# Edge attribute tiles transposed beside layer A and loaded transposed by the gated layer

## The diff under test

For every second group of layer A the changed kernel loads one attribute tile, transposes it on TensorE into bank 6 or 7, copies it on ScalarE into one of four buffers `attT`, and stores it to HBM (`turned`). Layer A's results of the second matrix use two banks (4 and 5) instead of four. Layer C loads the transposed tile straight into `attT`, without the transposes and the copy; the matmul with `Wa` now comes first of the three that make the logits. As its buffer is read by that matmul, the load of the next tile into it waits for the finished logits (`C["logits"]`) instead of the finished transposes (`C["edgeT"]`). Lines of a branch for irregular inputs, which does not run, are left out below.

```diff
--- before.py
+++ after.py
@@ -136,6 +136,7 @@
         x1 = nc.dram_tensor("x1", (N, D), F32, kind="Internal").ap()
         sums = nc.dram_tensor("sums", (N + P, D), F32, kind="Internal").ap()
         msgs = nc.dram_tensor("msgs", (E, D), F32, kind="Internal").ap()
+        turned = nc.dram_tensor("turned", (TILES * P, TILE), F32, kind="Internal").ap()
 
 
         consts = sb("consts", [P, CONST_COLS])
@@ -230,7 +231,7 @@
         norm1 = sb("norm1", [P, SLOTS, J, D])
         srcT = sb("srcT", [P, J, P])
         dstT = sb("dstT", [P, J, P])
-        attT = sb("attT", [P, J, P])
+        attT = [sb(f"attT{u}", [P, J, P]) for u in range(UNITS)]
         gate = sb("gate", [P, J, P])
         half_msg = sb("half_msg", [P, J, P])
         msgT = sb("msgT", [P, J, P])
@@ -268,14 +269,15 @@
                     "gathered": slot_sems(f"{name}_gathered"), "stored": slot_sems(f"{name}_stored")}
 
         GIN = "index built agg hT mm1 hid mm2 out"
-        A = {**layer_sems("a", GIN + " y"), "x": x, "w1": weights["W1a"], "b1": bias["b1a"], "w2": weights["W2a"], "norm": False, "any": False, "no": 0}
+        A = {**layer_sems("a", GIN + " y"), "x": x, "w1": weights["W1a"], "b1": bias["b1a"], "w2": weights["W2a"], "norm": False, "any": False, "no": 0, "banks": 2}
         B = {**layer_sems("b", GIN + " y stats chain normed"), "res": slot_sems("b_res", BODY),
-             "x": h1, "w1": weights["W1b"], "b1": bias["b1b"], "w2": weights["W2b"], "b2": brow_bf["b2b"], "norm": True, "any": False, "no": 1}
+             "x": h1, "w1": weights["W1b"], "b1": bias["b1b"], "w2": weights["W2b"], "b2": brow_bf["b2b"], "norm": True, "any": False, "no": 1, "banks": SLOTS}
         C = {"name": "c", **sems("c", "index built edgeT edges logits gatemm half msgT msgmm msg xT xTs sumT aggT w1 hid w2 y "
                                       "stats chain normed w wb y2 stats2 out"),
              "in": slot_sems("c_in", UNITS), "res": slot_sems("c_res", UNITS), "gathered": slot_sems("c_gathered", UNITS), "att": slot_sems("c_att", UNITS),
              "msgs": slot_sems("c_msgs", UNITS), "blocks": slot_sems("c_blocks"), "stored": slot_sems("c_stored"), "x": x1, "any": False, "no": 2}
 
+        T = {"rows": slot_sems("t_rows", UNITS), "stored": slot_sems("t_stored", UNITS), **sems("t", "turned copied")}
         A_any, B_any, C_any = ({**L, "any": True} for L in (A, B, C))
         G = sems("any", "filled zero turn index wide across same again repeats keep rows att summed old new scattered")
         s_any = sem("s_any")
@@ -324,6 +326,10 @@
 
         def member(pair, i):
             return (pair[0], 2 * pair[1] + i)
+
+        def turned_at(r, u, L):
+
+            return (r, u // 2) if L["no"] == 0 and not L["any"] and u % 2 == 1 else None
 
         def run_units(eng, step, lead, lag):
             first = max(1, -(-lag // UNITS))
@@ -639,7 +645,7 @@
                         if last := group_at(r, u, 3):
                             lr, lu = last
                             dve.wait_ge(L["mm2"], upto(lr, lu))
-                            v.tensor_tensor(xres[lu][:], by_j(banks[4 + lu % SLOTS]), b2a[:].to_broadcast([P, J, D]), ALU.add).then_inc(L["y"], 1)
+                            v.tensor_tensor(xres[lu][:], by_j(banks[4 + lu % L["banks"]]), b2a[:].to_broadcast([P, J, D]), ALU.add).then_inc(L["y"], 1)
                         return
 
 
@@ -825,15 +831,24 @@
                     if group := group_at(r, u, 2):
 
                         s = group[1] % 2
-                        acc = by_j(banks[4 + group[1] % SLOTS])
+                        acc = by_j(banks[4 + group[1] % L["banks"]])
                         pe.wait_ge(L["hid"], upto(*group))
-                        if before := group_at(r, u, 2 + SLOTS):
+                        if before := group_at(r, u, 2 + L["banks"]):
                             pe.wait_ge(L["y"], upto(*before))
                         if L["norm"]:
                             te.matmul(acc, ones_bf[:], L["b2"], start=True, stop=False)
                         for j in range(J):
                             last = te.matmul(acc[:, j, :], hid[s][:, j, :], L["w2"][:], start=not L["norm"], stop=(not L["norm"] or j == J - 1))
                         last.then_inc(L["mm2"], 1)
+                    if group_at(r, u, 0) and (tile := turned_at(r, u, L)):
+                        s = tile[1]
+                        pe.wait_ge(T["rows"][s], 16 * (tile[0] + 1))
+                        if not isinstance(r, int) or unit_number(*tile) >= 2:
+
+                            pe.wait_ge(T["copied"], unit_number(*tile) - 1)
+                        for j in range(J):
+                            ins = te.transpose(by_j(banks[6 + s % 2])[:, j, :], eatt[s][:, j, :], ident)
+                        ins.then_inc(T["turned"], 1)
                 run(pe, step, 0, 2)
 
             def step_c(C, r, u):
@@ -883,8 +898,7 @@
 
                     s = tile[1]
                     pe.wait_ge(C["gathered"][s], (tile[0] + 1) * (16 * 2 * J))
-                    pe.wait_ge(C["att"][s], (tile[0] + 1) * 16)
-                    for rows, b in ((esrc, 0), (eatt, 2), (edst, 1)):
+                    for rows, b in ((esrc, 0), (edst, 1)):
                         if b == 1 and (not isinstance(r, int) or unit_number(*tile) > 0):
 
                             pe.wait_ge(C["msg"], unit_number(*tile))
@@ -895,11 +909,11 @@
                     first_layer(member(pair, 0), 0)
                     nodes(member(pair, 1))
                 if tile:
-                    pe.wait_ge(C["edges"], unit_number(*tile) * 3 + 1)
-                    te.matmul(by_j(banks[3]), weights["Ws"][:], srcT[:], start=True, stop=False)
-                    pe.wait_ge(C["edges"], unit_number(*tile) * 3 + 2)
-                    te.matmul(by_j(banks[3]), weights["Wa"][:], attT[:], start=False, stop=False)
-                    pe.wait_ge(C["edges"], unit_number(*tile) * 3 + 3)
+                    pe.wait_ge(C["att"][tile[1]], (tile[0] + 1) * 16)
+                    te.matmul(by_j(banks[3]), weights["Wa"][:], attT[tile[1]][:], start=True, stop=False)
+                    pe.wait_ge(C["edges"], unit_number(*tile) * 2 + 1)
+                    te.matmul(by_j(banks[3]), weights["Ws"][:], srcT[:], start=False, stop=False)
+                    pe.wait_ge(C["edges"], unit_number(*tile) * 2 + 2)
                     te.matmul(by_j(banks[3]), weights["Wd"][:], dstT[:], start=False, stop=True).then_inc(C["logits"], 1)
                     te.matmul(by_j(banks[0]), weights["Wm"][:], srcT[:], start=True, stop=True).then_inc(C["gatemm"], 1)
                 if pair:
@@ -975,12 +989,18 @@
                         act.wait_ge(L["y"], upto(*group))
                         buffer_free(group, L)
                         a.activation(outt[group[1] % SLOTS][:], xres[group[1]][:], ACT.Relu).then_inc(L["out"], 1)
+                    if group_at(r, u, 0) and (tile := turned_at(r, u, L)):
+                        s = tile[1]
+                        act.wait_ge(T["turned"], unit_upto(*tile))
+                        if not isinstance(r, int) or r > 0:
+                            act.wait_ge(T["stored"][s], 16 * tile[0])
+                        a.copy(attT[s][:], by_j(banks[6 + s % 2])).then_inc(T["copied"], 1)
                 run(act, step, 0, 7 if L["norm"] else 4)
 
             def edge_gates(L):
                 with act.Fori(0, ROW) as t:
                     act.wait_ge(L["edgeT"], t + 1)
-                    for into, b in ((srcT, 0), (dstT, 1), (attT, 2)):
+                    for into, b in ((srcT, 0), (dstT, 1), (attT[0], 2)):
                         ins = a.copy(into[:, 0, 0:ROWS], banks[b][:, 0:ROWS])
                     ins.then_inc(L["edges"], 1)
                     act.wait_ge(L["gatemm"], t + 1)
@@ -1018,8 +1038,8 @@
                         ins.then_inc(C["normed"], 1)
 
                 if tile:
-                    for n, (into, b) in enumerate(((srcT, 0), (attT, 2), (dstT, 1))):
-                        act.wait_ge(C["edgeT"], unit_number(*tile) * 3 + n + 1)
+                    for n, (into, b) in enumerate(((srcT, 0), (dstT, 1))):
+                        act.wait_ge(C["edgeT"], unit_number(*tile) * 2 + n + 1)
                         a.copy(into[:], by_j(banks[b])).then_inc(C["edges"], 1)
                 if pair:
                     hidden(member(pair, 0), 0)
@@ -1185,8 +1205,20 @@
 
             def layer(L, load, ahead, target, lag):
 
+                def load_rows(tile):
+                    q, s = unit_number(*tile), tile[1]
+                    if not isinstance(tile[0], int) or q >= UNITS:
+                        sp.wait_ge(T["turned"], unit_upto(*tile) - UNITS)
+                    base = tile_base(q) if isinstance(tile[0], int) else q * TILE
+                    sp.dma_start(eatt[s][:], attr[bass.ds(base, TILE), :].rearrange("(p j) f -> p j f", j=J)).then_inc(T["rows"][s], 16)
+
                 def step(r, u):
                     load(L, group_at(r, u, -ahead))
```

(17 more changed lines are left out.)

## The program it belongs to

```python
def gin(x, W1, b1, W2, b2):                      # layers A and B
    agg = segment_sum(x[src], dst, 50000)
    return relu(relu((x + agg) @ W1 + b1) @ W2 + b2)

x = layernorm(x + gin(gin(x, *a), *b))
# layer C
logits = x[src] @ Ws + bs + x[dst] @ Wd + bd + edge_attr @ Wa + ba
msg = sigmoid(logits) * (x[src] @ Wm + bm)
agg = segment_sum(msg, dst, 50000)
h = silu(concatenate([x, agg], -1) @ W1 + b1)
upd = layernorm(x + h @ W2 + b2) * gamma + beta
out = layernorm(x + upd)
```

## The kernel as it stood

| what | us |
|---|---|
| median of 3 runs | 1455.69 (1454.93 to 1458.73) |
| the profiled execution: its own time | 1456.56 |
| its span | 1454.7 |
| TensorE matmul busy | 1298.0 (89%) |
| VectorE busy | 1143.7 (79%) |
| ScalarE busy | 883.9 (61%) |
| GpSimd busy | 923.7 (63%) |

### One profiled run, no edit

How to read it: one execution, slowest core, us unless ns; L and a number is a source line. 1 busy time by engine, 2 the same in 40 slices (tenths; PEclk the granted TensorE clock), 3 DMA queues, 4 the chain that set the end, 5 groups by cost and what they waited for, 6 DMA issues and landing times.

```text
span 1454.7 us, 32656 instructions
## 1 busy us (share of the span) xinstructions
PE 1298.0 (89%) x7761; PEld 1015.1 (70%) x7761; DVE 1143.7 (79%) x4244; ACT 883.9 (61%) x1864; POOL 923.7 (63%) x958
## 2 busy tenths in 40 slices
PE   1599999999789999999982899999999999999983
PEld 0487777777668787777762677777777777777762
DVE  5365665665559999999992299999999999999996
ACT  0133333333337777777783478877778888777865
POOL 5577777777477777777745777666666666666200
PEclk9999999999999999999995999999999999999996
DMA  5476666666478888888854566666666666666531
GB/s 78 129 214 206 203 204 205 203 204 206 146 233 247 267 274 266 273 266 269 267 186 124 176 185 204 207 210 206 205 207 193 206 199 197 205 205 206 163 127 64
DMA packets 208617, 292.20 MB, mean 201 GB/s; under 512 B 47242, under 2 KB 93136, under 8 KB 208566
## 3 DMA queue, kind: packets, MB, share of 16 engines
q1 hardware_dynamic: 165558, 229.09, 46.9%
q0 software_dynamic: 30400, 62.37, 17.8%
q10 hardware_dynamic: 12608, 0.20, 0.6%
HBM read 201.92 MB, written 89.60 MB: 200 GB/s over the span
## 4 chain that ended last, share of the span: by engine, by line
PE 44%; DVE 21%; issue 11%; DMA 11%; POOL 6%; ACT 4%; DVEq 1%; SPq 1%; ACTq 0%; POOLq 0%
PE bank L816 5%; DMA x<-outt 5%; PE bank L879 5%; DVE stats L532 5%; POOL xsrc L1066 4%; DMA xsrc<-in_x,index 4%; PE bank L868 4%; PE bank L835 4%; PE bank L854 4%; PE bank L824 3%; PE bank L913 3%; PE bank L892 3%; PE bank L819 2%; ACT outt L952 2%; DVE sel L525 2%
## 5 line engine op out<-in xcount | busy, mean ns | idle before, releaser
L952 ACT ACTIVATE outt<-ysum,off,rstd 128x128 f32<-128x128 f32 x784 | 322.4, 485 | 80.3 <-DMA x<-outt 66.9
L1066 POOL DMA_INDIRECT xsrc<-h,index x270 | 267.5, 991 | 95.6 <-issue 70.2
L1066 POOL DMA_INDIRECT xsrc<-in_x,index x270 | 256.2, 949 | 94.2 <-issue 70.1
L1066 POOL DMA_INDIRECT esrc<-x,index x196 | 188.1, 960 | 170.6 <-DVE index L516 88.1
L525 DVE TENSOR_SCALAR sel<-consts,dst_local 128x188 f32<-128x188 f32 (+6 forms) x1026 | 284.4, 317 | 0.6 <-issue 0.2
L816 PE MATMUL bank<-sel,xsrc 128*128 128x188 f32 (+6 forms) x1368 | 226.4, 305 | 51.8 <-DMA xsrc<-in_x,index 34.0
L816 PEld LDWEIGHTS bank<-sel,xsrc 128*128 128x128 f32 x1368 | 205.7, 192 | 59.8 <-issue 55.9
L1066 POOL DMA_INDIRECT edst<-x,index x196 | 193.6, 988 | 59.7 <-issue 59.7
L532 DVE BATCH_NORM_STATS2 stats<-ysum 128x6 f32<-128x256 f32 x588 | 222.5, 420 | 5.0
L967 ACT ACTIVATE hid<-bank,col_b1a 128x512 f32<-128x512 f32 x98 | 67.4, 688 | 229.5 <-PE bank L824 229.5
L636 DVE COPY hT<-bank 128x512 f32<-128x512 f32 x98 | 67.8, 692 | 137.7 <-PE bank L819 137.7
(11 more groups left out here) (134 smaller groups left out, 2476.3 us busy)
## 6 DMA issues: line engine op xcount, KB each, us to landing
xin<-in_x SPq DMA_DIRECT2D x98, 256.0 KB, 3.6
xin<-h SPq DMA_DIRECT2D x98, 256.0 KB, 3.3
xres<-in_x SPq DMA_DIRECT2D x98, 256.0 KB
xin<-x SPq DMA_DIRECT2D x98, 256.0 KB, 4.1
h<-outt SPq DMA_DIRECT2D x97, 256.0 KB
x<-outt SPq DMA_DIRECT2D x97, 256.0 KB
out_dram<-outt SPq DMA_DIRECT2D x97, 256.0 KB, 2.2
xsrc<-msgs SPq DMA_DIRECT2D x342, 64.0 KB
```

What stands on the lines that cost most here:

```text
L952: last = a.activation(outt[u % SLOTS][:, j, :], value[:, j, :], ACT.Identity, bias=ln["off"][:, c:c + 1], scale=ln["rstd"][:, c:c + 1])
L1066: g.indirect_dma_start(dest, None, rows, bass.IndirectOffsetOnAxis(ap=index, axis=0)).then_inc(done, 16)
```

## Timing with the edit

Slower: a run takes 1.1% more time than it did.

The changed kernel takes 1472.13 us (median of 4 runs, 1470.92 to 1473.74) against 1456.08 us of the kernel before: ratio 1.0112, 95% interval 1.0095 to 1.0129. The forecast was 1469 us, slower.

A forecast was written before the change was run, and what follows sets the result against it. It took TensorE to run nearly without gaps in layer C before, and SyncE's held queue, bringing message blocks late, to set the step after. Sum: 1455.7 + 4 (layer A) + 10 (layer C) = 1469 us, range 1437 to 1492.

The forecast's parts named there:

- The main cause: Layer C, SyncE's queue: the attribute load waits for the logits, held some 4 us later, with the next pair's message blocks behind.
- The size of that chain: Layer C: 8.6 us from logits to L868 (5.3 to first block, 1.5 more blocks, 2.2 landing); step about 12.8 us.
- Layer A: Layer A: 38 tiles bring 17 us of transposes, using up TensorE's 16.4 us of gather waits; 4 us charged.
- The 21 us that layer C was to gain without the hold: Layer C, TensorE: removing four attribute transposes is worth at most 0.44 x 49 = 21 us.
- 1439 us: Strongest way to the other side: blocks land 0.7 us sooner, TensorE's shortened step stands, 1455.7 + 4 - 21; faster 0.33.
- a shortened step of 12.15 us: Layer C: step without the attribute transposes' 0.44 us, to which 0.7 us is added, giving about 12.8 us.
- 7.9 us: Layer C: time from logits to L868 without waits, about 1098.4 - 1090.5, the step shortened by 0.44 us.
- 10 us for layer C: Layer C: the step becomes 0.2 us longer than now, some 10 us in all.
- The chance given to a faster kernel: Whole kernel: chance 0.33 of faster, against 0.07 same and 0.60 slower.

## Review

### Why the prediction was right in sum, and which step of it failed

**The main cause, right.** In each step of layer C, SyncE issues the refill of an attribute buffer ahead of the message blocks of the next pair of groups, and a wait in front of the refill holds all that follows. The change moved that wait from the transposes to the logits. The blocks then come so late that TensorE waits for them: between 800 and 1400 us 60.4 us in front of weight loads and 25.5 us in front of matmuls (the two overlap, so they don't add up to time lost), where the kernel before had no such wait. With the refill issued one unit later, so that the logits it waits for are long done, and all else as in the changed kernel, these waits vanish and the time falls from 1472.1 to 1458.9 us: the hold costs 13 of the 16 us. The wait alone, put into the kernel before, makes it slower as well, by 5.7 us, so it needs no other part of the change to do harm; in the changed kernel it does more, and why is open (below).

**The size of that chain, nearly right.** The prediction put 8.6 us from the logits to the block matmul; the changed kernel's timeline shows 8.4 to 8.6 us where the first group has three blocks and 9.1 to 9.3 us where it has four. Of its terms, 4.9 us from the refill to the first block measured 4.9 to 5.1 us, and 3.7 us for issuing and landing the blocks measured 3.1 to 3.9 us; the 0.35 us from the logits to the refill's issue were left out. It put the step at 12.8 us; it is 12.73 us. The chain closes on itself (block matmul, logits 4.0 us later, load issue, registers, blocks, block matmul of the next step), so its length sets the step whatever TensorE could do otherwise: the chain that ended last between 1080 and 1100 us runs over these pieces and over no line of VectorE. The registers are the dear part: from the attribute load to the first block 4.9 to 5.1 us, in which seven first edges are loaded, one every 0.63 us (3.75 us from the start of the first to that of the seventh). The Trainium skill, "DMA: Bandwidth & Descriptors", section "Latency and other measured facts", gives a floor of about 600 ns for a `tensor_load`. The trace agrees for a load with the register operations behind it, 0.63 us; the record of the load alone lasts 0.27 us.

**Layer A, right.** The added transposes were to use up TensorE's waits for gathers and cost 4 us. The waits fell from 16.4 to 2.7 us between 100 and 360 us, layer A ended 3.6 us later, and with layer A's part of the change alone the kernel was 2.5 us slower (0.7 to 4.4).

**The 21 us that layer C was to gain without the hold, wrong.** The prediction took TensorE, without visible gaps, for what set the step of 12.54 us before, and the transposes' 0.44 us as worth 0.44 x 49 = 21 us; it gave 1439 us as the time if the hold did not bind. With the hold taken out the step was 12.46 us, only 0.07 us (3.4 us in 48 steps) below the kernel before, and the time 1458.9 us. VectorE set the step before already: with 0.40 us a step of its work left out of the kernel before (most of one product with gamma), and no change to TensorE, the step fell by 0.28 us and the time to 1442.3 us. TensorE's own step, transposes included, is thus 12.26 us or less; in that run VectorE waits for TensorE in 34 steps, where it did so 7 times before. With the hold and the same VectorE work both taken out of the changed kernel, its step is 12.17 us, only 0.09 us below these 12.26 us: TensorE then waits 0.24 us in 41 steps for a ScalarE copy, at the place where the attribute transposes had stood. The rows that tell of VectorE were in the trace before. Waits of TensorE's weight loads from 800 to 1400 us:

```profile
PEld bank L913 <- DVE msgT L730: 12.4, 39, 2.3
```

In 39 of 47 steps TensorE waits at L913, the product with the messages, for VectorE's `msgT`. The total, 0.26 us a step, is nearly what the step fell by. The timeline of VectorE, over one step of the kernel before:

```profile
1084.69 0.69 DVE L689 TENSOR_TENSOR ysum<-bank,xin 128x512 f32<-128x512 f32 x1
...
1088.63 0.17 DVE L571 SCALAR_TENSOR_TENSOR rest<-rest,var 128x16 f32<-128x16 f32 x1
1088.84 0.18 DVE L573 SCALAR_TENSOR_TENSOR rstd<-rest,rstd 128x16 f32<-128x16 f32 x1
1089.05 0.17 DVE L569 TENSOR_TENSOR rest<-rstd 128x16 f32<-128x16 f32 x1
...
1091.57 0.69 DVE L721 TENSOR_TENSOR norm<-norm,gamma 128x512 f32<-128x512 f32 x1 [0.47 <-ACT norm L1017]
...
1094.24 0.68 DVE L730 SCALAR_TENSOR_TENSOR msgT<-gate,half_msg 128x512 f32<-128x512 f32 x1
...
1097.28 0.69 DVE L689 TENSOR_TENSOR ysum<-bank,xin 128x512 f32<-128x512 f32 x1
```

And TensorE's, the same kernel:

```profile
1094.43 0.60 PE L848 MATMUL bank<-consts,xin 128*128 128x128 f32 x4
1094.97 1.16 PE L913 MATMUL bank<-W1g,msgT 128*128 128x128 f32 x8
```

From this L689 to the same one of the next step (a step has two) it is 12.59 us, and VectorE's only wait marked there is 0.47 us for ScalarE; the rest is work, and gaps of 0.04 us between small operations that need each other's result, which no busy share counts. On TensorE the wait for `msgT` shows as 0.1 us between L848 and L913 and as a longer L913, as its matmuls' ends are modelled. The Trainium skill, "Perfetto Trace Analysis", section "Identifying the Most-Contended Engine", says that matmul busy time is a poor measure, that the share of weight loads is a better one, and that for VectorE the busy share is fair. The trace agrees: over 800 to 1400 us matmuls are busy 99% (593.66 of 600 us), weight loads 73% (440.32), VectorE 89% (532.26), and VectorE set the step.

**Why the sum came out although that step was wrong.** The chain over SyncE is longer than both engines' steps, so the forecast of the slower kernel did not depend on which of them set the step before. In the prediction's own sum, a shortened step of 12.15 us plus 0.7 us by which 8.6 us exceed 7.9 us, TensorE's shortening stands in the 12.15 and in the 7.9 and so cancels: what is left is 8.6 us plus 4.25 us from the block matmul to the logits, and the latter measured 4.0 to 4.2 us. The forecast is close because both its terms are: 10 us for layer C against 9 us, and 4 us for layer A against 2.5 to 3.6 us. The 4 us were charged without a sum behind them, so that fit is in part luck. The 2 to 4 us that remain up to the 16 measured are no more than what layer B, not changed, varies by between the profiled executions (6.5 us). The chance given to a faster kernel did depend on the step that failed: it rested on 1439 us, and without the hold the kernel is still 2 us slower than before, as layer C's gain of 3.4 us is not more than what is lost ahead of it (its first tile starts 4.3 us later than before, 797.0 against 792.7 us).

**What stays open.** The wait alone gives layer C a step of 12.63 us, the whole change one of 12.73 us; the first block matmul follows the blocks' issue 0.1 to 0.4 us later in the latter, and what delays it was not isolated.

### What to carry to other kernels

A buffer that is read later than before is also free later; look at what its refill's wait stands in front of in the issuing engine's program, and let the refill wait for an older step, or put it behind the urgent transfers. Before work is taken from TensorE because its matmul row is full, look for waits of its weight loads on other engines: a row of 0.26 us a step here meant that VectorE, at 89% busy, set the step. Work taken from one place of an engine's program can also uncover a wait that it had filled. Moving work to a stage whose slack was just as large as the work cost a few us here, not nothing.

### What the runs showed of the hardware that was not expected

A cut of 0.40 us in one VectorE operation shortened a step in which TensorE's matmuls were busy 99.8% of the time (1000 to 1100 us) by 0.28 us. A quarter of the columns took VectorE 0.29 us instead of 0.69 us. VectorE's chain of operations on 16 columns, 0.17 us each, starts one every 0.21 us in the kernel before.
